# Three sorted expert layers: order of the first weight loads, and row buffers of the last layer

**Profiler page.** The page is one execution under the profiler, slowest core; times in us unless marked ns, Lnnn a source line. Parts: engine busy times, 40 slices in busy tenths (PEclk is TensorE's granted clock), DMA queues, the critical chain, the costliest instruction groups (busy, mean ns, idle before and its releaser), DMA issues. The chain is left out here.

```text
span 2059.9 us, 26351 instructions
## 1 busy us (share of the span) xinstructions
PE 1567.7 (76%) x7782; PEld 1190.1 (58%) x7783; DVE 1078.1 (52%) x2928; ACT 534.8 (26%) x1112; POOL 666.6 (32%) x479
## 2 busy tenths in 40 slices
PE   5777698989709954367999979819884899997465
PEld 3654475767608943254776756618774466665454
DVE  6999887878562312552222247722112488882111
ACT  3655243333202310110000002301000166662110
POOL 2544057575535465413000000020002277770001
PEclk9999798999759986687999989959997799998687
DMA  7950541313167944114676630045772377760265
GB/s 267 335 157 0 206 126 2 84 2 84 1 238 231 345 123 77 32 36 145 215 182 217 215 105 1 1 148 177 234 211 97 92 199 200 200 191 21 97 235 172
DMA packets 166956, 293.48 MB, mean 142 GB/s; under 512 B 83114, under 2 KB 123290, under 8 KB 156626
## 3 DMA queue, kind: packets, MB, share of 16 engines
q1 hardware_dynamic: 76514, 235.20, 34.1%
q0 software_dynamic: 89920, 52.89, 12.5%
q10 hardware_dynamic: 432, 4.22, 0.5%
HBM read 240.22 MB, written 51.63 MB: 142 GB/s over the span
## 5 line engine op out<-in xcount | busy, mean ns | idle before, releaser
L792 POOL DMA_INDIRECT cells<-cell_add,cell x165 | 332.7, 2016 | 320.8 <-DMA cells<-cell_add,cell 110.9
L1839 POOL DMA_INDIRECT edge_rows<-node_tables,e_srci x168 | 167.4, 996 | 97.9 <-issue 50.6
L1959 PE MATMUL psum<-rgcn_all_h,rgcn_cells 125*125 125x256 f32 x800 | 177.2, 384 | 6.0 <-DVE rgcn_cells L1916 5.8
L1959 PEld LDWEIGHTS psum<-rgcn_all_h,rgcn_cells 125*125 125x125 f32 x800 | 152.1, 190 | 33.4 <-issue 10.5
L1405 POOL DMA_INDIRECT sorted_tokens<-xn,slot x20 | 25.0, 1251 | 425.7 <-POOLq L1024 402.6
L519 PE MATMUL psum<-const,xn 125*128 125x125 f32 x100 | 24.0, 422 | 133.4 <-DVE xn L575 129.0
L635 PE MATMUL psum<-kT,q_halves 128*125 128x313 f32 x352 | 120.0, 428 | 3.5 <-PEq L804 2.3
L2208 PE MATMUL psum<-moe_tokens,moe_first 128*114 128x128 f32 x816 | 103.2, 292 | 20.5 <-DMA moe_first<-in_moe_first 17.6
L2508 DVE TENSOR_TENSOR edge_pre<-psum,edge_rows 128x512 f32<-128x512 f32 x168 | 112.5, 683 | 9.4 <-PE psum L2413 8.6
L2208 PEld LDWEIGHTS psum<-moe_tokens,moe_first 128*114 128x114 f32 x816 | 100.9, 195 | 25.4 <-DMA moe_first<-in_moe_first 22.0
L1414 POOL DMA_INDIRECT moe_back<-sorted_results,slot x15 | 18.6, 1238 | 282.5 <-DMA sorted_results<-moe_y 278.5
(11 more groups left out here) (474 smaller groups left out, 3346.7 us busy)
## 6 DMA issues: line engine op xcount, KB each, us to landing
cells<-zeros SPq DMA_DIRECT2D x2, 12500.0 KB, 64.9
rgcn_cells<-cells SPq DMA_DIRECT2D x40, 625.0 KB, 4.1
rgcn_more_cells<-cells SPq DMA_DIRECT2D x40, 625.0 KB, 5.2
moe_first<-in_moe_first SPq DMA_DIRECT2D x17, 1369.0 KB, 16.7
moe_first<-in_moe_first SPq DMA_DIRECT2D x17, 1030.0 KB, 8.0
pairs<-key_rows SPq DMA_DIRECT2D x12, 1375.0 KB, 10.6
moe_second<-in_moe_second SPq DMA_DIRECT2D x12, 1152.0 KB, 6.7
moe_wd<-in_moe_down SPq DMA_DIRECT2D x12, 1152.0 KB, 7.8
```

Of the source, the lines that this page charges most:

```text
L792: k.nc.gpsimd.indirect_dma_start(out=k.cells[n % 2], out_offset=bass.IndirectOffsetOnAxis(ap=k.cell[:, n:n + 1], axis=0), in_=k.cell_add[: ...
L1839: k.nc.gpsimd.indirect_dma_start(out=rows[:, :], out_offset=None, in_=table, in_offset=bass.IndirectOffsetOnAxis(ap=index[:, n:n + 1], axi ...
L1959: m = t.matmul(P[0:NP, 4 + b // 2, (b % 2) * D:(b % 2 + 1) * D], near[u % 4][0:NP, r * NODES + b * NP:r * NODES + (b + 1) * NP], ah[j % 2] ...
```

**Starting point.**

| | before |
|---|---|
| time, median of 3 runs | 2057.49 us (2045.05 to 2062.55) |
| time of the profiled execution | 2061.74 us |
| its span | 2059.9 us |
| TensorE matmul busy | 1567.7 us (76%) |
| VectorE busy | 1078.1 us (52%) |
| GpSimd busy | 666.6 us (32%) |
| ScalarE busy | 534.8 us (26%) |
| bytes moved by DMA | 293.48 MB, mean 142 GB/s |

**Task.**

```
# layer 0: top 2 of 8 experts, 256 -> 1024 -> 256, gelu
# layer 2: top 2 of 8 experts, 256 -> 682 -> 256, silu(x w1) * (x w3), then w2
# layer 3: one shared 256 -> 1024 with gelu, then top 1 of 8 experts, 1024 -> 256
y = sum over the chosen experts e of gate[node, e] * expert_e(x[node])
x = x + y
```

**Patch.** In the three layers SP issues the weights of the first tile alone before it waits for the scatters. After the wait it issues the tokens of tile 0, then the tokens and weights of tiles 1 and 2. In layer 0 ScalarE waits for the scatters before it issues its three pair loads. In layer 3 the two row buffers become five, one for each node block, in a tile that an earlier layer used for weights (`wconv`); the wait of block b for the scatter of block b - 2 goes, and one semaphore counts all five scatters.

```diff
--- before.py
+++ after.py
@@ -1482,12 +1482,14 @@
                     sp.dma_start(xr[t % RING][:, :], k.sorted[t * LANES:(t + 1) * LANES, :]
                                  ).then_inc(x_loaded[t % RING], 16)
 
-                for t in range(RING):
-                    first(t)
-                    second(t)
+                first(0)
+                second(0)
                 sp.wait_ge(scattered, 16 * NB * TOP)
                 for t in range(RING):
                     tokens(t)
+                    if t:
+                        first(t)
+                        second(t)
                 for t in range(TILES):
                     if t + RING < TILES:
                         sp.wait_ge(gelu_done, 2 * t + 2)
@@ -1558,6 +1560,7 @@
 
             @block.scalar
             def _(act):
+                act.wait_ge(scattered, 16 * NB * TOP)
                 for c in range(12, 15):
                     load_pairs(k, nc.scalar, c)
                 for t in range(TILES):
@@ -2573,14 +2578,14 @@
     RING, H = 3, tiles * 128
     with ExitStack() as st:
         k.stack = st
-        hr = [k.sb(f"moe3_rows{s}", [NP, H]) for s in range(2)]
+        hr = [k.wconv[0:NP].rearrange("p i a n -> p (i a n)")[:, b * H:(b + 1) * H] for b in range(NB)]
         w = [k.sb(f"moe3_wd{s}", [128, tiles * D + D]) for s in range(RING)]
         xr = [k.sb(f"moe3_sorted{s}", [LANES, H]) for s in range(RING)]
         xT = [k.sb(f"moe3_turned{s}", [128, tiles, LANES]) for s in range(2)]
         y = [k.sb(f"moe3_y{s}", [LANES, D]) for s in range(2)]
         back = [k.sb(f"moe3_back{b}", [NP, D]) for b in range(NB)]
         w_loaded, x_loaded = ([k.sem(f"moe3_{n}{s}") for s in range(RING)] for n in ("w_loaded", "x_loaded"))
-        stored, scattered = ([k.sem(f"moe3_{n}{s}") for s in range(2)] for n in ("stored", "scattered"))
+        stored, scattered = [k.sem(f"moe3_stored{s}") for s in range(2)], k.sem("moe3_scattered")
         returned = [k.sem(f"moe3_returned{b}") for b in range(NB)]
         rows_given, rows_ready, turned, left_ready, right_ready, down_given, y_ready, step = (k.sem(f"moe3_{s}") for s in (
             "rows_given", "rows_ready", "turned", "left_ready", "right_ready", "down_given", "y_ready", "step"))
@@ -2598,12 +2603,12 @@
                     sp.dma_start(xr[t % RING][:, :], k.sorted_hidden[t * LANES:(t + 1) * LANES, :]
                                  ).then_inc(x_loaded[t % RING], 16)
 
-                for t in range(RING):
-                    weights(t)
-                sp.wait_ge(scattered[0], 16 * 3)
-                sp.wait_ge(scattered[1], 16 * 2)
+                weights(0)
+                sp.wait_ge(scattered, 16 * NB)
                 for t in range(RING):
                     tokens(t)
+                    if t:
+                        weights(t)
                 for t in range(TILES1):
 
                     sp.wait_ge(y_ready, t + 1)
@@ -2619,7 +2624,7 @@
                     pool.wait_ge(rows_ready, 2 * b + 2)
                     nc.gpsimd.indirect_dma_start(
                         out=k.sorted_hidden, out_offset=bass.IndirectOffsetOnAxis(ap=k.slot[0:NP, b, 0:1], axis=0),
-                        in_=hr[b % 2][:, :], in_offset=None).then_inc(scattered[b % 2], 16)
+                        in_=hr[b][:, :], in_offset=None).then_inc(scattered, 16)
                 pool.wait_ge(stored[0], 16 * (TILES1 - TILES1 // 2))
                 pool.wait_ge(stored[1], 16 * (TILES1 // 2))
                 gather_results(k, pool, 1, TILES1, back, returned)
@@ -2669,10 +2674,8 @@
             def _(act):
                 for b in range(NB):
                     act.wait_ge(rows_given, b + 1)
-                    if b >= 2:
-                        act.wait_ge(scattered[b % 2], 16 * (b // 2))
                     for half in range(2):
-                        nc.scalar.activation(hr[b % 2][:, half * 512:(half + 1) * 512], P[0:NP, 2 * (b % 2) + half, :],
+                        nc.scalar.activation(hr[b][:, half * 512:(half + 1) * 512], P[0:NP, 2 * (b % 2) + half, :],
                                              ACT.Copy).then_inc(rows_ready, 1)
                 for t in range(TILES1):
                     act.wait_ge(turned, t + 1)
```

**Outcome.** Change in run time: -1.0%.

The changed kernel took 2033.78 us in the median (2020.13 to 2053.15, 9 runs), the kernel before 2045.05 us (2041.50 to 2062.55, 9 runs in all). The ratio is 0.9897, with a 95% interval of 0.9862 to 0.9932: 21 us faster, 14 to 28 by the interval (2045 x 0.0103, 0.0138 and 0.0068). The ratio compares the fast runs alone, which leaves out the one of 2053.15 us. The two medians lie only 11.3 us apart: of the 9 times of the kernel before five are 2041 to 2045 us and four 2050 to 2063, and in the two sets of runs that the experiments are measured against its median was 2054.59 and 2051.99 us. The profiled execution took 2037.33 us, its span was 2035.5 us.

The account below looks back on a forecast made before the run. TensorE was taken to idle at each expert layer's start while SP waits 28.0, 26.5 and 24.6 us for scattered rows. Gains of 3, 12 and 7 us make 22, less 4: 2057.5 - 18, about 2039 us, range 2022 to 2056.

Parts of the forecast that it names:

- its 7 us: Last expert layer: five row buffers end the chain of scatters waiting for one two blocks earlier; 7 us gained.
- its 12: Layer 2: 13 us of waiting at DMA share 0.33 should go, and the loop's start takes most moved weights; 12 us gained.
- layer 0's 3: Layer 0: the tile loop keeps TensorE and DMA engines full, so nearly all is given back; 3 us gained.
- the rest being bytes that must still land: Last layer: the wait of 24.6 us beyond the 7 us counted is transfer that the change cannot remove.
- the loop's start [...] takes most of the moved weights: Layer 2: the tile loop's start, at a DMA share of 0.49 over 20 us, has room for most moved weights.
- its 4 us for late weights of tile 1: Tile loops: 4 us taken off the summed gain of 22 us because weights of tile 1 come late.
- The way to a slower kernel: Each layer: scatters held by their own small packets land only 5 us sooner; about 2070 us. Slower by over 1%: 0.05.
- 28 us of moved transfers on a waiting TensorE: Slower case, second half: of 44 us of moved transfers some 28 fall where TensorE waits, added to the time.

**Why the prediction was right or wrong.**

The kernel was predicted at 18 us faster, 2039 us; it became 21 us faster (14 to 28 by the interval), 2033.78 us in the median. It counted from 2057.5 us, the median of three runs; the kernel before has since had medians of 2045.05, 2054.59 and 2051.99 us, so the gain is the better test than the time. **The main cause is the start of the last expert layer: there the rows scattered to HBM are complete 12.7 us sooner, because no scatter waits any longer for a row buffer and two thirds of the first weights no longer share the DMA engines with the scatters.** With the change in that layer alone the kernel was 13.5 us faster (8 to 20), and the layer took 92.0 to 96.4 us in three traces with it, against 103.2 to 109.5 in three without: 93.5 and 106.4 in the mean. The sum of the prediction was near, but its terms were not: the last layer gave about twice its 7 us, layer 2 by the best figures less than its 12, and of layer 0's 3 nothing is shown. That the sum came out near is in part luck.

- *Layer 3, "7 us" gained: right mechanism, half the size; the step that failed is "the rest being bytes that must still land".* The prediction counted the one scatter of 7.16 us at the end of the chain, and took the rest of the wait for bytes that must land anyway. With two row buffers three scatters landed one behind the other (12.26, 7.62 and 7.16 us), and in the second and third the DMA engines were busy 0.40 and 0.25 of the time, so it was not their full load that held these two (windows of the trace before; the last two figures are that share and GB/s):

```profile
1951.30:1959.00 7.70, 1.85 (x8) 1.55 (x8) 0.00 (x0) 0.71 (x2) 2.36 (x2) 0.50 0.40 107
1960.40:1967.60 7.20, 0.00 (x0) 0.00 (x0) 0.00 (x0) 0.00 (x0) 1.18 (x1) 0.50 0.25 79
```

With five buffers alone, and all weights still ahead, the tokens were loaded 9 us sooner (25.0 us behind the first transpose, 34.1 before); with the new order alone 5 us sooner (29.0); with both 12.7. So the two parts add nearly in full, and 8 to 9 of the 13 us are the buffers' (29.0 to 21.4, and 34.1 to 25.0). Nor was anything given back: the tile loop took 66.0 us in the old form and 65.6 in the new, in the means of three traces each (68.9, 62.9, 66.1 and 64.2, 64.2, 68.4).

- *Layer 2, "12 us" gained: the wait went as predicted; the step that failed is that the gain is kept because "the loop's start [...] takes most of the moved weights".* The wait shrank by 14.7 us: tokens went out 32.6 us behind the first scatter in the mean of five traces of the old form, and 17.9 in three of the new. The quiet stretch at the loop's start did take the bytes: over the first 20 us from TensorE's first matmul the DMA share was 0.84 instead of 0.24, and about the same behind that. So this half of the step held. But the loop as a whole became 12.1 us longer: 164.9 us in the mean of the old form (156.9 to 174.7), 177.0 in the new (173.9 to 181.2). TensorE waited for the first weights of a tile 14.1 us in all in the old form (9.2 to 17.6) and 23.1 in the new (20.8 to 25.6); its matmuls were busy 145.8 and 149.1 us, the rest of the difference. The prediction had no term for longer waits in the loop but its 4 us for late weights of tile 1, and these did not show here: the second tile's matmuls waited no longer than before. (In layer 0 TensorE did stop 5.72 us for its second tile.) A free DMA share was read as room that makes moved loads free, and it did not make them so. Why the loop stays behind is not shown. One reading is that the head start of two tiles' weights had carried the loop over part of its waits, since a ring of three lets a later tile's load start only when a buffer comes free. Against it as the whole cause: of the 12.1 us only 2.5 were lost by the end of the fourth tile and 2.1 in the next six, but 7.6 in the last seven, long after the moved weights had landed; no run had a longer ring. By the traces 2.6 us remain of the layer's length (202.0 and 199.4 us, in forms that scatter by 18 and 7 us); with the change in this layer alone the kernel was 9.6 us faster, 2 to 17. How much of the 21 us is layer 2's stays open between these.

- *Layer 0, "3 us" gained and nearly all given back: no gain is shown, and the reason was wrong.* The prediction took the tile loop as what ends the layer, full on TensorE and DMA. TensorE was in fact done 6.7 us sooner (157.9 instead of 164.6 us behind the first scatter), so its loop did not give nearly all back, and still the layer was no shorter. For the layer ends with GpSimd's gathers, and ahead of these in its program stand indirect adds for another layer, each of which waits for the landing of the one two before it. They were done at 771 us in the trace before and at 772 in the trace after, 22 and 35 us behind TensorE's last matmul, and the first gather followed within 0.3 us. The two traces fit a loss of the loop's quiet start to the moved loads: before, an add waited 15.10 us for a landing, and then six ran 2.3 to 2.5 us apart up to 633 us; after, the wait was 17.75 us, and the next add waited 3.82 us again. The layer took 192.9 us in the one trace of the new form, against 186.5 to 191.3 in six traces of the old form; a loss is likely, and its size isn't settled. With layer 0 alone put back to its old form the kernel was 38 us faster than the kernel before (19 to 58, the layer 186.5 us long), an interval that overlaps the 14 to 28 of the whole change.

- *The way to a slower kernel* asked that the scatters be held by their own packets and land only 5 us sooner in each layer. By the issue of the first tokens they were complete 16.5, 15.2 and 12.7 us sooner in layers 0, 2 and 3. Its second half, 28 us of moved transfers on a waiting TensorE, came closer: TensorE's loops gave back 12.1 us in layer 2 and 9.8 in layer 0 (16.5 us sooner at the start, 6.7 at the end), and none in layer 3.

Two errors cancelled: layer 3 gave about twice its term, and layers 0 and 2 together less than theirs. By the times the parts close: 13.5 us with the last layer's change alone and 9.6 with layer 2's alone make 23.1, against 21 for all, which leaves nothing for layer 0, each with an uncertainty of 6 us or more. By the traces they don't. The layer terms from the means of the traces (-12.9, -2.6 and +4.0) sum to 11.5 us, below the interval of the measured 14 to 28; from the one trace before and the one after they sum to 20.5, but the trace before has the longest layers 2 and 3 of all. Some us of the measured gain are therefore not placed in a layer.

**What to carry to other kernels.**

A chain of scatters that wait for buffers costs each scatter's full landing time; when space that an earlier stage has left is at hand, give each its own buffer and let the landings overlap before looking at the bytes. Loads moved behind a wait are not free merely because the DMA engines are half idle behind it: layer 2's loop already waited 14.1 us for such loads, and 23.1 with the moved ones, so look at the loop's waits by tile and not at the DMA share alone. And before a stage's engine is made faster, look for what the stage ends with: in layer 0 it was another engine's queue of unrelated work.

**What the runs showed of the hardware that wasn't expected.**

- One indirect scatter of 125 rows of 4 KB to HBM took 7.2 to 7.4 us to land where at most one other scatter was in flight at a time and one weight load had been issued ahead; with three weight loads ahead the first took 12.26 us. In the kernel before, the last one took 7.16 us at a DMA share of 0.25. Five issued 1.5 us apart were all landed 17.3 us after the first issue (1930.72 to 1948.04 us). Waiting for landings in turn is what made them expensive.
- The same form of layer 2's tile loop took 156.9 to 174.7 us in five traces. The granted clock over the loop, a mix of its two levels (0.50 and 1.00 of 2.4 GHz in the rows), went with it: 0.98 of full speed in the shortest, 0.93 in the longest; and so did TensorE's waits for weights, 9.2 and 17.6 us. Single traces of this kernel can't settle a difference of a few us in that layer.
- Layer 0's first scatter came between 579.0 and 585.4 us in the eight traces, although nothing ahead of it was changed in any of them. What makes this spread was not found.
